# Attention kernel: the product with V ahead of the output product in every unit

**Trace summary.** The page is one execution under the profiler, slowest core; times in us unless marked ns, Lnnn a source line. Parts: engine busy times, 40 slices in busy tenths (PEclk is TensorE's granted clock), DMA queues, the critical chain, the costliest instruction groups (busy, mean ns, idle before and its releaser), DMA issues.

```text
span 700.4 us, 15171 instructions
## 1 busy us (share of the span) xinstructions
PE 672.2 (96%) x4843; PEld 438.2 (63%) x4843; DVE 584.3 (83%) x1359; ACT 499.2 (71%) x1868; POOL 388.0 (55%) x528
## 2 busy tenths in 40 slices
PE   7687999999999999999999999999999999989996
PEld 6464566666666666666666666666666666655663
DVE  6888898788868886888779988999899987878985
ACT  6677667677876787678767786578676665576884
POOL 1766766555655665566655665666656665631200
PEclk9999999999999999999999999999999999999999
DMA  8588568658775787568656776589755554420011
GB/s 277 135 191 150 111 124 177 119 111 167 175 140 115 143 195 152 112 141 187 124 110 129 173 168 125 107 176 180 139 103 105 114 113 76 76 52 11 32 44 46
DMA packets 200286, 89.73 MB, mean 128 GB/s; under 512 B 182672, under 2 KB 182800, under 8 KB 200208
## 3 DMA queue, kind: packets, MB, share of 16 engines
q1 hardware_dynamic: 200208, 88.78, 60.2%
HBM read 42.60 MB, written 2.10 MB: 64 GB/s over the span
## 4 chain that ended last, share of the span: by engine, by line
PE 83%; DVE 6%; POOL 4%; issue 3%; ACT 2%; DMA 1%; SPq 0%; DVEq 0%; POOLq 0%; ACTq 0%
PE b_o L1371 7%; PE b_o L1373 7%; PE b_o L1372 7%; PE b_kv L1371 7%; PE b_kv L1373 7%; PE b_kv L1372 7%; PE b_q L1371 7%; PE b_q L1373 7%; PE b_q L1372 7%; PE b_o L1550 2%; PE b_up L1517 2%; PE b_s L1371 2%; PE b_s L1373 2%; PE b_s L1372 2%; PE b_ot L1373 2%
## 5 line engine op out<-in xcount | busy, mean ns | idle before, releaser
L662 ACT ACTIVATE prob<-b_s,s_neg,wstat 128x128 f32<-128x128 f32 x256 | 113.7, 454 | 73.3 <-DVE s_neg L973 73.3
L1371 PE MATMUL b_kv<-ws,kvt 128*128 128x256 f16 x512 | 140.4, 274 | 2.7 <-DMA kvt<-xs 1.5
L1372 PE MATMUL b_kv<-ws,kvt 128*128 128x256 f16 x512 | 140.3, 274 | 0.0
L1373 PE MATMUL b_kv<-ws,kvt 128*128 128x256 f16 x512 | 140.3, 274 | 0.0
L1371 PE MATMUL b_q<-ws,kvt 128*128 128x512 f16 x256 | 97.8, 382 | 9.4 <-DVE qn L962 8.1
L1372 PE MATMUL b_q<-ws,kvt 128*128 128x512 f16 x256 | 97.7, 381 | 0.0
L1373 PE MATMUL b_q<-ws,kvt 128*128 128x512 f16 x256 | 97.5, 381 | 0.0
L1371 PE MATMUL b_o<-ws,ot 128*128 128x512 f16 x256 | 97.0, 379 | 0.2 <-DVE ot L998 0.2
L1372 PE MATMUL b_o<-ws,ot 128*128 128x512 f16 x256 | 97.0, 379 | 0.0
L1373 PE MATMUL b_o<-ws,ot 128*128 128x512 f16 x256 | 97.0, 379 | 0.0
L549 POOL TENSOR_TENSOR qs<-qn,qs 128x512 f16<-128x512 f32 x64 | 74.0, 1156 | 39.9 <-DVE qs L967 39.9
(11 more groups left out here) (173 smaller groups left out, 1758.2 us busy)
## 6 DMA issues: line engine op xcount, KB each, us to landing
f_raw<-w_ffn SPq DMA_DIRECT2D x48, 352.0 KB, 3.5
w_raw<-w_attn SPq DMA_DIRECT2D x32, 336.0 KB, 3.8
w_raw<-w_attn SPq DMA_DIRECT2D x16, 352.0 KB, 3.8
w_raw<-w_attn SPq DMA_DIRECT2D x16, 256.0 KB, 3.1
acc<-x SPq DMA_DIRECT2D x8, 256.0 KB, 3.5
ctx_raw<-ctx_t SPq DMA_DIRECT2D x8, 256.0 KB, 4.1
qt<-qs SPq DMA_TRANSPOSE x128, 2.7
y<-res SPq DMA_DIRECT2D x8, 256.0 KB, 2.0
```

What stands on the lines that cost most here:

```text
L662: e = act.activation(prob[:, i, :], b_s[:, i * P:(i + 1) * P], ACT.Exp, bias=s_neg[:, i:i + 1], scale=s_scale, accum_out=p_sum[:, i:i + 1])
L1371: pe.matmul(dst, hi, rhi, start=first, stop=False)
L1372: pe.matmul(dst, hi, rlo, start=False, stop=False)
L1373: return pe.matmul(dst, lo, rhi, start=False, stop=last)
```

**Starting point.**

| what | value |
|---|---|
| time, median of 3 runs (lowest to highest) | 702.14 us (701.63 to 702.41) |
| profiled execution: its own time, its span | 702.16 us, 700.4 us |
| TensorE matmul busy | 672.2 us (96%) |
| VectorE busy | 584.3 us (83%) |
| ScalarE busy | 499.2 us (71%) |
| GpSimd busy | 388.0 us (55%) |
| chain that ended last, TensorE's share | 83% |

**Computes.**

```python
def block(x, ctx):
    h = layernorm(x)                          # latents
    kv = concatenate([ctx, h], axis=1)        # 128 keys per sequence
    q = rms_norm(heads(h @ Wq, 32), q_norm_w) # 32 heads of 128
    k = rms_norm(heads(kv @ Wk, 8), k_norm_w) # 8 key heads, 4 query heads share one
    v = heads(kv @ Wv, 8)
    p = softmax(q @ k.T / sqrt(128))
    x = x + merge(p @ v) @ Wo
    h = layernorm(x)
    # bitlinear: 8-bit activations per row, ternary weights
    return x + bitlinear(silu(bitlinear(h, w_gate)) * bitlinear(h, w_up), w_down)
```

**Modification.** TensorE's two last products in a unit's turn change places. ScalarE's copy into `ot` additionally waits until the output product of the unit before has read that buffer, which TensorE's order gave before. The order after the loop over the units stays.

```diff
             def high_ot(n):
                 act.wait_ge(pv_mm, n + 1)
+                need(act, o_mm, n)
                 act.activation(ot[:, 0, :], b_ot[:, :], ACT.Copy, scale=1.0 / TOP).then_inc(ot_hi_done, 1)
...
+                if n >= 3:
+                    pv(n - 3)
                 if n >= 4:
                     if n - 4 in FIRST:
                         pe.wait_ge(w_lo_done, (ORDER[n - 4][0] + 1) * NP)
                     out_product(n - 4)
-                if n >= 3:
-                    pv(n - 3)
```

**After the run.** The edit cost 1.3% of the run time.

The changed kernel took 710.48 us in the median of four runs (709.23 to 714.59) against 702.0 us before: ratio 1.0134, 95% interval 1.0108 to 1.0159, so 8.5 us slower. The profiled execution took 709.73 us, its span is 707.9 us against 700.4 us, so the trace shows 7.5 us of it.

A forecast was written before the change was run, and what follows sets the result against it. The prediction took TensorE to bound the middle of the kernel; two heavy episodes (1.2 and 0.9 us) plus 0.4 us for VectorE added 2.5 us to 702.1 us, giving 704.6 us, range 702.5 to 707.2 us.

The forecast's parts named there:

- Where TensorE is the bound, each new wait adds to the end: Middle of the kernel, 330 to 560 us: TensorE is busy all 230.00 us, so any wait there is added to the end.
- A late chain's stalls cost their largest deficit, not their sum: Heavy units, where the VectorE, ScalarE and GpSimd loop runs late: one stall covers the next deficit; each episode costs its largest.
- Two episodes, 1.2 and 0.9 us: TensorE waits for late transposes at about 450 to 495 us, costing 1.2 us, and at 513 to 566 us, costing 0.9 us.
- VectorE, held up by the later output product, 0.2 us in each heavy episode: Output product ends about 0.65 us later; VectorE, waiting for it, enters each heavy episode later, adding 0.2 us per episode.
- ScalarE's further wait gains and costs nothing: ScalarE's copy starts when both products are done, as before: nothing gained.
- The end: Last turns of the kernel: the prediction set no separate term for them.
- the sum of 2.5 us: Whole kernel: 1.2 and 0.9 us for the two heavy episodes plus 0.4 us for VectorE.

**Why the prediction had the cause right and the size wrong.**

**The main cause.** The change made the kernel 8.5 us slower (710.48 against 702.0 us) because the product with V now starts 2.59 us earlier in TensorE's turn, ahead of the output product, and its input, transposed by DMA into `pt`, lands too late for that in ten turns of 64. The new waits for `pt` come to 6.8 us in the trace. With the product made to read the transpose of one unit earlier, and TensorE's new order and ScalarE's further wait in place, the kernel took 703.24 us against 702.18 us before; with the product put in the middle of the output product it took 704.96 us. Before, the output product stood in that gap and covered the transpose; the change removed no work in exchange.

**Where TensorE is the bound, each new wait adds to the end.** Right. Between 330 and 560 us TensorE was busy all 230.00 us before and 226.78 us after, and over the turns of units 33 to 57 the changed kernel fell 4.35 us further behind.

**A late chain's stalls cost their largest deficit, not their sum.** Right, and it can be worked out. In the trace of before, the lead is the time from the issue of the transpose to the start of the product that uses it. The deficit of a turn is 2.59 us, plus what the transpose took from issue to use in the changed kernel (there the product waits for it), less that lead. The table has the turn with the largest deficit of each stretch.

| turn of unit | lead before | issue to use after | deficit | lost in the stretch |
|---|---|---|---|---|
| 8 | 3.45 | 3.39 | 2.53 | 2.34 (turns 4 to 9) |
| 49 | 5.15 | 4.82 | 2.26 | 2.26 (turns 46 to 49) |
| 56 | 4.90 | 3.30 | 0.99 | 1.01 (turns 50 to 57) |

The turn of unit 48 has a deficit of 1.41 us by the same sum (2.59 + 3.72 - 4.90); with that of the turn of unit 49 this makes 3.67 us, but the stretch lost 2.26.

**Two episodes, 1.2 and 0.9 us.** The prediction let TensorE wait only in two heavy stretches, where VectorE also splits weights and makes ternary ones. This is the step that failed, in two ways. First, it listed the heavy stretches from about 450 us on and put the opening at nothing, without a reason: there one transpose was issued only 3.45 us ahead of its use, the shortest lead of all that the change shortened, and that stretch lost 2.34 us. TensorE waited there for VectorE already (4.8 us between 56 and 119 us before the change), and its order mattered all the same. Second, it took a landing not far above the median of 3.1 us. It allowed for a slower one, up to the maximum of 5.2 us, but didn't look in which turn it falls. In the turn of unit 49 the transpose took 4.82 us from issue to use, which made the first episode 2.26 us instead of 1.2; the second measured 1.01 us against 0.9.

The trace of before held both, since a slow landing can be read even where the lead is long enough to hide it. The view of the tile `pt`, held to one transpose of the kernel before, gives its landing, first in the turn of unit 8, then in that of unit 49:

```profile
DMA to landing us min/median/max: 3.3/3.3/3.3
...
DMA to landing us min/median/max: 4.7/4.7/4.7
```

With these, 2.59 + 3.3 - 3.45 = 2.44 us for the opening and 2.59 + 4.7 - 5.15 = 2.14 us for the first heavy episode could have been worked out ahead of the run.

**VectorE, held up by the later output product, 0.2 us in each heavy episode.** Real, but it fell elsewhere. In the light stretch, from 120 to 330 us, the addition's wait rose from 9.9 to 18.0 us, and the next transpose was issued up to 0.57 us later. In the turn of unit 33 that, with 4.39 us from issue to use, ate a lead of 6.69 us: 2.59 + 4.39 + 0.56 - 6.69 = 0.85 us; the turn lost 0.86. Two more light turns, of units 25 and 40, lost 0.15 and 0.22 us. In the heavy turns VectorE comes late anyway, and when they began the transpose was issued no later than before (2.81 us into the turn, against 2.82 before).

**ScalarE's further wait gains and costs nothing.** Right: alone, in the old order, it gave 702.18 us, the time of the kernel before.

**The end.** The prediction gave it nothing; 1.0 us was lost from the turn of unit 58 on. The last turn of the loop lost 0.39 us of it: its transpose was issued 0.66 us later than before, and the trace shows a wait for `pt` of 0.21 us. Another 0.6 us came after the last instruction of VectorE, where the last store of the output took 2.6 us to land against 2.0 before. That the change caused this is not shown: the store also took 2.0 us with the older transpose read, where the change is in place, and 2.7 with the product in the middle of the output product.

The mechanism, then, was the one forecast; the sum of 2.5 us was low by some 6 us against the measured medians. In the trace the opening is 2.3 of it, the light turns (of units 10 to 45) 1.2, the excess of the two heavy episodes 1.1 and 0.1, and the end 1.0. Against that stand the 0.4 us for VectorE that the heavy episodes didn't cost and the 0.3 us that the changed kernel was ahead. What remains, about 1 us, is that the medians lie further apart (8.5 us) than the two profiled executions (7.5 us). Why single transposes took 4.4 to 4.8 us stays open in part: issuing the large feed-forward load behind the transpose instead of ahead of it made the landing quick in some turns (3.07 us in the turn of unit 27, at least 3.81 in every other trace), but in the turn of unit 49 it shortened it only from 4.82 to 4.39 us.

**What to carry to other kernels.**

Before a consumer is moved forward on the engine that bounds the kernel, take the lead of every one of its inputs, from issue to use, in every turn, the opening too, and subtract the shift: the smallest remainder counts, not the typical one, and no wait in the old trace shows it. The old trace does show each transfer's landing, hidden or not. Work that can run while a transfer is under way belongs between its issue and its consumer; here half of the output product in that gap was worth 5.5 us. Set against each lead the landing of that very turn, not the median.

**What the runs showed that was not expected.**

The same transpose into `pt` takes 3.0 us at best and 3.1 us in the median, but in single turns up to 4.8 us in the changed kernel and 5.2 us in the kernel before. Most slow ones come in turns with weight loads under way, but most quick ones do too, so that doesn't tell them apart. The turn of unit 49 had a slow one in all six traces, 4.1 to 4.8 us. Also, TensorE's time up to the start of unit 4's turn differs by up to 1.5 us between executions that run the same code there (54.8 to 56.3 us), so a difference of that size in one trace before that turn is not a finding. The turns of units 4 to 9 are steadier: they took 62.56 us in the kernel before, 62.60 us with only ScalarE's wait added and 62.63 us with the older transpose read, so the 2.34 us that the changed kernel lost there stand out.
